# Layer-1 recurrence: the pair products of a block issued by the Vector engine instead of GpSimd

## The chip, the cores and the metric

The kernel runs on one core of a Trainium2 chip. A core has five engines with instruction streams of their own that meet only through semaphores: TensorE (PE in the rows, its weight loads PEld), the Vector engine (DVE), the Scalar engine (ACT), GpSimd (POOL) and the Sync engine (SP), which here only issues transfers. The metric is the device time of one execution in microseconds.

## The reference

The program is a two-layer decoder on `x` of shape 4 x 512 x 128. Only the first part of layer 1 matters here: a recurrence over 512 tokens, for each of 4 x 16 heads, with a state `S` of 8 x 8 numbers.

```
def step(S, ins):
    r_t, w_t, k_t, v_t, a_t, b_t = ins
    Sa = jnp.einsum('bhvk,bhk->bhv', S, a_t)
    S = S * jnp.exp(w_t)[:, :, None, :] + Sa[..., None] * b_t[:, :, None, :] + v_t[..., None] * k_t[:, :, None, :]
    o = jnp.einsum('bhvk,bhk->bhv', S, r_t)
    return (S, o)
```

`r, w, k, v, a, b` are projections of the normed tokens (`a` and `b` scaled to unit length per head). The outputs `o` are normed per head, gated, projected and added to `x`. Ahead of it stand attention, cross attention and a routed feed-forward of layer 0; behind it cross attention and a routed feed-forward of layer 1.

## The kernel before, in words

**Layout.** For the recurrence the 128 partitions hold 4 batches x 16 heads x 2 halves of the rows of `S` (4 of its 8 rows each), so one instruction advances all heads. Two tokens are taken in one step: with products of the two tokens' vectors prepared ahead, `S` two tokens on follows from `S` by four Vector instructions. The 512 tokens are 256 steps. They are cut into 4 tiles (`c`) of 64 steps, a tile into 4 blocks (`blk`, 0 to 15 in all, `k = blk % 4` within the tile) of 16 steps (`s`, 0 to 15).

**A step** (`dve_steps`) is a chain, each instruction behind the one before: L1032 multiplies the old state by three prepared rows (96 numbers a partition), L1035 sums two of the products over `k`, L1037 multiplies the sums by two rows (64), and L1040 adds four terms to the new state `hist[s]`.

**What is prepared for a block**, all in fp32, from `seqs` and `seq_v`, which a transfer brings per tile:
- `pool_pairs_a` (called pairs a below): six instructions, L978, L979, L981 and L984 with 256 numbers a partition and two inputs, and the copies L983 and L986 with 128. They read `seqs` at every second token, 8 bytes apart.
- `dve_dots`: L994, a sum of 512 numbers into 64, behind step 8 of the block before.
- `pool_pairs_b` (pairs b): L1003 and L1006 with 256 numbers, then L1008, L1011 and L1015 with 512 (`v` times `k` for both tokens, and their sum, one term of every step of the block). In L1008 and L1011 one input is read along `k` at a stride of 512 or 64 bytes and the other is a number repeated 8 times. L1006, L1011 and L1015 each wait for results of the same function.

**What is made of a block's states**, on GpSimd: `pool_products` (called the products: L1050 ahead of a wait for the block's last step, then L1055, L1060, L1061, L1063, L1065, L1068), then `dve_outputs` (L1077 on DVE, behind step 12 of the next block) and `pool_outputs` (L1086). All sizes are small, and all these inputs and outputs lie in SBUF.

**Order.** It is written out by hand. DVE's stream is the steps, with the work of other stages put between them at fixed token numbers (`dve_steps(dve, c, t0, t1)` in the main program): the norm of the next tile behind steps 2 and 7 of a tile, its mixes L882 behind steps 13 and 16, its unit lengths (two reciprocals L895 and two products L900) behind step 24, the output norm of the last tile later. GpSimd's stream is a loop over the blocks, in which it runs pairs a, the norm of the next tile (in the first block of tiles 0 to 2), the products of the block before, pairs b, and the outputs. Each buffer of a block exists twice. SP issues the transfers of `seqs` for tile `c + 1` once its unit lengths are stored.

Of the kernel before, what the change touches and what calls it, by code (L numbers as in the profile page):

```python
# [13 lines left out]
ALU = mybir.AluOpType  # L14
# [6 lines left out]
NT = T // P  # L21
# [10 lines left out]
HB, PB = 32, 16  # L32
LAG, NPR = 16, 8
NB = P // HB


def per(i, count, n):

    return i * count + n


def decoder(nc, io, out):
    with ExitStack() as ctx:
# [922 lines left out]
            t0 = (blk % NB) * HB  # L966
            return seq_v[:, (blk // NB) % 2, :, t0 + 1 - first:t0 + HB:2]

        def pool_pairs_a(pool, blk):

            buf = blk % 2
            two = [P, 2, DH, PB]
            pool.wait_ge(r.seq, per(blk // NB, 192, 192))
            if blk >= 2:

                pool.wait_ge(r.step, (blk - 1) * PB)
            kb = seq_of(blk, KB, 1)
            pool.tensor_tensor(dot_prod[:, buf, 0:2, :, :], kb, seq_of(blk, PLACE[A_], 0).unsqueeze(1).to_broadcast(two), ALU.mult)  # L978
            pool.tensor_tensor(dot_prod[:, buf, 2:4, :, :], kb, seq_of(blk, PLACE[R_], 1).unsqueeze(1).to_broadcast(two),  # L979
                               ALU.mult).then_inc(r.dprod, 1)  # L980
            pool.tensor_tensor(kb_w[:, buf, :, :, :], kb, seq_of(blk, PLACE[W_], 0).unsqueeze(1).to_broadcast(two), ALU.mult)  # L981

            pool.tensor_copy(by_state[:, buf, 0, :, :], seq_of(blk, PLACE[A_], 1))  # L983
            pool.tensor_tensor(by_state[:, buf, 1:3, :, :], seq_of(blk, slice(PLACE[A_], PLACE[W_] + 1), 0),  # L984
                               seq_of(blk, PLACE[W_], 1).unsqueeze(1).to_broadcast(two), ALU.mult)
            pool.tensor_copy(rows_kb[:, buf, 2, :, :], seq_of(blk, PLACE[B_], 0)).then_inc(r.wr, 1)  # L986

        def dve_dots(dve, blk):

# [4 lines left out]
            dve.tensor_reduce(dots[:, blk % 2, :, :], dot_prod[:, blk % 2, :, :, :].rearrange("p x k t -> p x t k"), AX.X,  # L994
                              ALU.add).then_inc(r.dots, 1)

        def pool_pairs_b(pool, blk):

            buf = blk % 2
            two = [P, 2, DH, PB]  # L1000
            pool.wait_ge(r.dots, blk + 1)
            pool.wait_ge(r.wr, blk + 1)
            pool.tensor_tensor(kb_dot[:, buf, :, :, :], dots[:, buf, 0:2, :].unsqueeze(2).to_broadcast(two),  # L1003
                               rows_kb[:, buf, 2, :, :].unsqueeze(1).to_broadcast(two), ALU.mult).then_inc(r.kbd, 1)
            pool.wait_ge(r.kbd, blk + 1)
            pool.tensor_tensor(rows_kb[:, buf, 0:2, :, :], kb_dot[:, buf, :, :, :], kb_w[:, buf, :, :, :], ALU.add).then_inc(r.rows, 1)  # L1006
            wide = [P, PB, I, DH]
            pool.tensor_tensor(vk[:, 1, :, :, :], v_of(blk, 0).rearrange("p i t -> p t i").unsqueeze(3).to_broadcast(wide),  # L1008
                               seq_of(blk, PLACE[K_], 0).rearrange("p k t -> p t k").unsqueeze(2).to_broadcast(wide), ALU.mult)
            pool.wait_ge(r.rows, blk + 1)  # L1010
            pool.tensor_tensor(vk[:, 0, :, :, :], v_of(blk, 1).rearrange("p i t -> p t i").unsqueeze(3).to_broadcast(wide),  # L1011
                               rows_kb[:, buf, 0, :, :].rearrange("p k t -> p t k").unsqueeze(2).to_broadcast(wide),
                               ALU.mult).then_inc(r.vkp, 1)
            pool.wait_ge(r.vkp, blk + 1)
            pool.tensor_tensor(terms[:, buf, :, 5, :, :], vk[:, 0, :, :, :], vk[:, 1, :, :, :], ALU.add).then_inc(r.vk, 1)  # L1015

        def dve_steps(dve, c, t0, t1):
# [52 lines left out]
        def dve_outputs(dve, blk):  # L1070
# [762 lines left out]
        def _(dve):  # L1833
# [46 lines left out]
            dve_outputs(dve, NT * NB - 1)  # L1880
# [42 lines left out]
        def _(pool):  # L1923
# [157 lines left out]
```

## Time and profile before

| what | us |
|---|---|
| median of 3 runs | 1922.98 |
| lowest and highest | 1917.44, 1931.04 |
| the profiled execution | 1917.93 |
| its span | 1916.1 |

All durations below come from the profiled execution. The span is the time from its first to its last recorded instruction, 1.8 us less than its time. Engines are busy for these shares of the span: PE 65%, PEld 34%, DVE 58%, ACT 30%, POOL 22%. In the page's 40 slices of the span (47.9 us each) the recurrence is slices 21 to 31: the row of DVE shows 8 or 9 tenths in the first ten of them, and that of PE 0 to 3. An instruction's duration in the trace includes the time in which it has started but stands still. Line numbers are those of the kernel before.

### The profile page before, as it was taken

Reading aid. Unit: us, or ns where it says so; the run is one execution under the profiler, and the core shown is the slowest. Engines: PE = TensorE matmul, PEld = TensorE weight load, DVE = VectorE, ACT = ScalarE, POOL = GpSimd, SP = SyncE. Lnnn points to the kernel's source line nnn. Section 1 sums busy time; section 2 is a strip of 40 time slices with the busy share of each in tenths; the row PEclk is TensorE's granted clock in tenths of the full one; section 3 lists DMA queues with packets and bytes.
Section 4 is the critical chain, followed back from the end, with each engine's and each line's share of the span. In section 5 each row is a group of like instructions: output and inputs, shape, how many; then the busy total and the mean of one; then the engine's idle time right before and its main releaser. Section 6 shows DMA issues by size and latency. Waiting matters only on the chain.

```text
span 1916.1 us, 21880 instructions
## 1 busy us (share of the span) xinstructions
PE 1242.0 (65%) x7620; PEld 644.2 (34%) x7620; DVE 1116.9 (58%) x3052; ACT 573.6 (30%) x1079; POOL 425.1 (22%) x565
## 2 busy tenths in 40 slices
PE   5999999999999799998120021031010466667887
PEld 2444444344433377776010000010000244453332
DVE  5666665665463122222289999999996344434553
ACT  0455655555455333332110010010000033332222
POOL 2232220000000000000144544534543022211222
PEclk7899999999899799999665565565555577665555
DMA  2000000000000200000403013031100221100000
GB/s 83 13 14 14 15 15 1 14 2 13 2 1 1 99 1 1 1 1 1 93 22 71 0 44 60 0 78 26 40 9 11 43 55 25 22 8 0 1 1 22
DMA packets 58849, 44.38 MB, mean 23 GB/s; under 512 B 8418, under 2 KB 54914, under 8 KB 58002
## 3 DMA queue, kind: packets, MB, share of 16 engines
q1 hardware_dynamic: 58490, 42.58, 9.5%
q8 instruction: 61, 1.00, 0.2%
q10 hardware_dynamic: 248, 0.40, 0.1%
q14 instruction: 50, 0.40, 0.1%
HBM read 28.14 MB, written 10.20 MB: 20 GB/s over the span
## 4 chain that ended last, share of the span: by engine, by line
DVE 29%; PE 23%; issue 5%; DMA 4%; POOL 3%; ACT 1%; SPq 1%; POOLq 0%; DVEq 0%; ACTq 0%
DVE terms L1037 6%; PE st_bank L756 6%; DVE terms L1032 6%; DVE hist L1040 5%; DVE sums L1035 3%; PE smax_bank L746 3%; PE st_bank L746 3%; PE st_bank L1479 3%; DMA q_stack<-scr_q 2%; POOL t L1393 1%; PE st_bank L1450 1%; DVE o_seq L1077 1%; PE smax_bank L1467 1%; DVE inv L895 1%; PE smax_bank L1442 1%
## 5 line engine op out<-in xcount | busy, mean ns | idle before, releaser
L458 PE MATMUL st_bank<-q_t,k_t 32*128 32x512 f32 (+4 forms) x1152 | 352.3, 571 | 7.0 <-ACT probs L626 5.8
L626 ACT ACTIVATE probs<-st_bank 128x512 f32<-128x512 f32 (+3 forms) x576 | 273.4, 526 | 223.4 <-PE st_bank L458 220.1
L438 PE MATMUL smax_bank<-k_t,q_t 32*128 32x512 f32 (+3 forms) x490 | 181.5, 577 | 6.3 <-DMA k_t<-qk_f 5.6
L458 PEld LDWEIGHTS st_bank<-q_t,k_t 32*128 32x128 f32 (+1 forms) x1152 | 120.7, 181 | 180.9 <-ACT probs L626 121.7
L708 PE MATMUL mix_bank<-ident,xn 128*128 128x128 f32 x32 | 9.4, 448 | 215.8 <-DVE xn L534 215.8
L651 POOL TENSOR_SCALAR sdev<-meanvar 128x4 f32<-128x4 f32 x24 | 5.5, 229 | 638.5 <-DVE meanvar L528 638.5
L438 PE MATMUL mix_bank<-k_t,q_t 32*128 32x512 f32 (+3 forms) x270 | 140.9, 603 | 0.0
L478 PE MATMUL pv_bank<-probs,v_aug 128*32 128x512 f32 (+4 forms) x1152 | 135.2, 541 | 2.6 <-ACT heads_T L638 1.8
L438 PE MATMUL st_bank<-k_t,q_t 32*128 32x512 f32 (+3 forms) x264 | 135.7, 595 | 0.1
L819 DVE SCALAR_TENSOR_TENSOR x_sb<-st_bank,gates,x_sb 128x128 f32<-128x128 f32 x128 | 36.0, 345 | 160.0 <-PE st_bank L756 160.0
L756 PEld LDWEIGHTS st_bank<-down,hidden 128*128 128x128 f32 x1024 | 119.9, 194 | 10.5 <-issue 10.5
L1037 DVE TENSOR_TENSOR terms<-sums,rows_kb 128x64 f32<-128x64 f32 x256 | 115.9, 453 | 8.7
L756 PE MATMUL st_bank<-down,hidden 128*128 128x128 f32 x1024 | 120.7, 277 | 0.0
L1032 DVE TENSOR_TENSOR terms<-hist,by_state 128x96 f32<-128x96 f32 x255 | 109.7, 430 | 8.4
L568 DVE TENSOR_REDUCE mx<-smax_bank 128x1 f32<-128x512 f32 x127 | 84.1, 686 | 47.9 <-PE smax_bank L438 24.2
L1104 PE MATMUL smax_bank<-o_T,blk_mean 128*128 128x512 f32 x8 | 8.2, 1134 | 156.0 <-DMA o_T<-scr_o 119.8
L1040 DVE TENSOR_REDUCE hist<-terms 128x32 f32<-128x128 f32 x256 | 94.8, 370 | 8.8
L676 POOL TENSOR_SCALAR_AFFINE_SELECT probs<-probs 128x256 f32<-128x256 f32 x128 | 52.7, 412 | 158.8 <-ACT probs L626 158.8
L708 PEld LDWEIGHTS mix_bank<-ident,xn 128*128 128x128 f32 x32 | 5.8, 195 | 219.5 <-DVE xn L534 208.7
L904 ACT ACTIVATE xs<-mix_bank 128x512 f32<-128x512 f32 x4 | 2.4, 597 | 236.0 <-PE mix_bank L708 236.0
L1135 ACT ACTIVATE o_sq<-o_cen 128x512 f32<-128x512 f32 x4 | 2.5, 630 | 230.6 <-DVE o_cen L1115 230.6
L846 ACT ACTIVATE hidden<-smax_bank 128x512 f32<-128x512 f32 x64 | 37.9, 597 | 112.0 <-PE smax_bank L746 112.0
(334 smaller groups left out, 2658.0 us busy)
## 6 DMA issues: line engine op xcount, KB each, us to landing
seqs<-scr_seq SPq DMA_DIRECT2D x40, 256.0 KB, 6.7
scr_seq<-dense SPq DMA_DIRECT2D x24, 256.0 KB, 2.3
q_stack<-scr_q SPq DMA_DIRECT2D x24, 128.0 KB
rope<-in_rope SPq DMA_DIRECT2D x2, 1024.0 KB, 5.8
q_t<-qk_f SPq DMA_DIRECT2D x32, 64.0 KB, 2.1
up<-in_up SPq DMA_DIRECT2D x1, 2048.0 KB, 8.3
down<-in_down SPq DMA_DIRECT2D x1, 2048.0 KB, 12.8
scr_q<-parts SPq DMA_DIRECT2D x4, 384.0 KB, 2.5
```

The costliest lines, as they stand in the source:

```text
L438: m = pe.matmul(to[:, 0:w], q_t[at, g, qt * P:(qt + 1) * P], k_t[at, g, 0:w], start=True, stop=True)
L458: pe.matmul(score_banks[u % 3][0:kn, 0:T - q0], k_t[at, g, k0:k0 + kn], q_t[at, g, q0:T], start=True, stop=True).then_inc(a.st, 1)
L478: m = pe.matmul(pv_bank[32 * j:32 * j + 32, q0:T], v_aug[0:kn, kt, 4 * g + j, :], probs[0:kn, (2 * v + j // 2) % NPR, j % 2, 0:T - q0], st ...
L568: dve.tensor_reduce(mx[:, G % 2, qt, j:j + 1], src, AX.X, ALU.max).then_inc(a.mx_done, 1)
L626: act.activation(probs[0:kn, q % NPR, k, 0:T - q0], score_banks[u % 3][0:kn, 0:T - q0], ACT.Exp).then_inc(a.ex, 1)
L746: pe.matmul(ring[k % 4], up0[:, e, n * P:(n + 1) * P], x0_T[:, c % 2, :], start=True, stop=True).then_inc(f.up, 1)
L756: m = pe.matmul(y_bank[e % 2][:, b * P:(b + 1) * P], hidden[:, e % 2, n, b * P:(b + 1) * P], down0[:, e, n, :], start=(n == 0), stop=(n == ...
L1032: dve.tensor_tensor(terms[:, buf, s, 0:3, :, :], prev.unsqueeze(1).to_broadcast([P, 3, I, DH]), by_state[:, buf, :, :, s].unsqueeze(2).to_ ...
L1035: dve.tensor_reduce(sums[:, buf, s, :, :], terms[:, buf, s, 0:2, :, :], AX.X, ALU.add).then_inc(r.sum, 1)
L1037: dve.tensor_tensor(terms[:, buf, s, 3:5, :, :], sums[:, buf, s, :, :].unsqueeze(3).to_broadcast([P, 2, I, DH]), rows_kb[:, buf, 1:3, :, s ...
L1040: dve.tensor_reduce(hist[:, buf, s, :, :], terms[:, buf, s, 2:6, :, :].rearrange("p x i k -> p i k x"), AX.X, ALU.add).then_inc(r.step, 1)
L1479: m = pe.matmul(y_bank[(e + 1) % 2][:, b * P:(b + 1) * P], h2_bf[0:HP[k], e % 2, k, b * P:(b + 1) * P], down1[0:HP[k], k, e, :], start=(k ...
```

## The change

The Vector engine issues what GpSimd issued as pairs a and pairs b. The instructions, their operands, their semaphores and their buffers stay as they are; only the engine and the places differ. For block `blk + 1` pairs a stand behind step 4 of block `blk`, the dots behind step 6 (before: 8), pairs b behind step 8. For block 0 all three stand ahead of the first step. The products and the outputs stay on GpSimd, whose loop now holds only them, the norm and the tile's difference `xx`. `dve_outputs` is now called `dve_summed`, unchanged. Up to L1040 the changed kernel has the same line numbers, in the functions of the recurrence behind it they are 5 higher.

```diff
-        def pool_pairs_a(pool, blk):
+        def dve_pairs_a(dve, blk):
...
-            pool.tensor_tensor(dot_prod[:, buf, 0:2, :, :], kb, seq_of(blk, PLACE[A_], 0).unsqueeze(1).to_broadcast(two), ALU.mult)
+            dve.tensor_tensor(dot_prod[:, buf, 0:2, :, :], kb, seq_of(blk, PLACE[A_], 0).unsqueeze(1).to_broadcast(two), ALU.mult)
...
-        def pool_pairs_b(pool, blk):
+        def dve_pairs_b(dve, blk):
...
-                if s == 8 and blk + 1 < NT * NB:
-                    dve_dots(dve, blk + 1)
+                if blk + 1 < NT * NB:
+                    if s == 4:
+                        dve_pairs_a(dve, blk + 1)
+                    if s == 6:
+                        dve_dots(dve, blk + 1)
+                    if s == 8:
+                        dve_pairs_b(dve, blk + 1)
                 if s == 12 and blk:
-                    dve_outputs(dve, blk - 1)
+                    dve_summed(dve, blk - 1)
...
+            dve_pairs_a(dve, 0)
             dve_dots(dve, 0)
+            dve_pairs_b(dve, 0)
...
-            pool_pairs_a(pool, 0)
-            pool_pairs_b(pool, 0)
             for blk in range(NT * NB):
                 c, k = blk // NB, blk % NB
-                ahead = blk + 1 < NT * NB
-                if ahead:
-                    pool_pairs_a(pool, blk + 1)
                 if k == 0 and c + 1 < NT:
                     pool_norm(pool, c + 1, r)
                 if blk:
                     pool_products(pool, blk - 1)
-                if ahead:
-                    pool_pairs_b(pool, blk + 1)
-                if blk:
                     pool_outputs(pool, blk - 1)
```

On the Vector engine, in block 0, behind step 4 and step 6 (a row without a sign stands in both kernels):

```order
 L1037 TENSOR_TENSOR terms<-sums,rows_kb 128x64
 L1040 TENSOR_REDUCE hist<-terms 128x32
...
+L978 TENSOR_TENSOR dot_prod<-seqs 128x256
+L979 TENSOR_TENSOR dot_prod<-seqs 128x256
+L981 TENSOR_TENSOR kb_w<-seqs 128x256
+L983 COPY by_state<-seqs 128x128
+L984 TENSOR_TENSOR by_state<-seqs 128x256
+L986 COPY rows_kb<-seqs 128x128
...
+L994 TENSOR_REDUCE dots<-dot_prod 128x64
 L1032 TENSOR_TENSOR terms<-hist,by_state 128x96
```

Six instructions now stand in the chain of steps behind step 4; the one of line 994 moved two steps forward. In the same way the five of pairs b now stand behind step 8.

On GpSimd, in a block that is not a tile's first, the stream from one block's outputs to the next (before, then after):

```order
-L1086 TENSOR_TENSOR o_seq<-o_seq,o_more 128x4x16
-L978 TENSOR_TENSOR dot_prod<-seqs 128x256
...
-L986 COPY rows_kb<-seqs 128x128
-L1050 TENSOR_TENSOR first_r<-seqs 128x128
-L1055 TENSOR_TENSOR o_prod<-hist,seqs 128x16x32
...
+L1091 TENSOR_TENSOR o_seq<-o_seq,o_more 128x4x16
+L1055 TENSOR_TENSOR first_r<-seqs 128x128
+L1060 TENSOR_TENSOR o_prod<-hist,seqs 128x16x32
+L1065 TENSOR_TENSOR o_prod<-hist,first_r 128x32
```

The six instructions of pairs a, which stood ahead of a block's products, are gone, and so are the five of pairs b behind them; the product `first_r` now follows the outputs, and the product from `hist` stands first behind the block's last step.

## Rows read from the trace of the kernel before

**Rows 1.** The page: busy time and instructions of each engine.

```profile
PE 1242.0 (65%) x7620; PEld 644.2 (34%) x7620; DVE 1116.9 (58%) x3052; ACT 573.6 (30%) x1079; POOL 425.1 (22%) x565
```

**Rows 2.** Engines by stretch: recurrence, block 12, last block (start:end, length, busy).

```profile
960.00:1471.00 511.00, 68.01 (x126) 29.38 (x126) 472.38 (x1147) 29.67 (x42) 230.78 (x298) 0.54 0.15 33
1354.75:1383.24 28.49, 0.00 (x0) 0.00 (x0) 26.27 (x67) 0.00 (x0) 14.67 (x19) 0.50 0.04 9
1446.65:1471.25 24.60, 0.00 (x0) 0.00 (x0) 22.45 (x65) 0.00 (x0) 4.96 (x8) 0.50 0.00 0
```

**Rows 3.** Instructions of two lines, whole kernel: min/median/max ns.

```profile
L1032 DVE TENSOR_TENSOR terms<-hist,by_state x255: 285/320/1640, 962.1 to 1469.9; 128x96 f32<-128x96 f32 x128
L1037 DVE TENSOR_TENSOR terms<-sums,rows_kb x256: 265/266/1368, 961.1 to 1470.6; 128x64 f32<-128x64 f32 x128
```

**Rows 4.** Groups by line and shape, DVE (busy us, mean ns, idle before).

```profile
L1037 DVE TENSOR_TENSOR terms<-sums,rows_kb 128x64 f32<-128x64 f32 x256 | 115.9, 453 | 8.7
L1032 DVE TENSOR_TENSOR terms<-hist,by_state 128x96 f32<-128x96 f32 x255 | 109.7, 430 | 8.4
L1035 DVE TENSOR_REDUCE sums<-terms 128x8 f32<-128x64 f32 x256 | 56.4, 220 | 8.8
...
L1122 DVE TENSOR_TENSOR o_n<-o_cen,o_inv 128x512 f32<-128x512 f32 x4 | 2.8, 693 | 0.1
...
L1600 DVE TENSOR_TENSOR res<-full,parts 128x308 f32<-128x308 f32 x1 | 0.5, 478 | 0.0
...
L1598 DVE CAST parts<-full 128x512 bf16<-128x512 f32 x1 | 0.4, 426 | 0.0
...
L1598 DVE CAST parts<-full 128x308 bf16<-128x308 f32 x1 | 0.3, 320 | 0.0
```

**Rows 5.** Timeline of block 7 (start us, us), DVE and POOL, with the dots.

```profile
1206.19 0.37 DVE L1040 TENSOR_REDUCE hist<-terms 128x32 f32<-128x128 f32 x1
1206.47 0.99 DVE L994 TENSOR_REDUCE dots<-dot_prod 128x64 f32<-128x512 f32 x1
1207.38 0.31 DVE L1032 TENSOR_TENSOR terms<-hist,by_state 128x96 f32<-128x96 f32 x1
...
1209.04 1.54 POOL L1008 TENSOR_TENSOR vk<-seq_v,seqs 128x512 f32<-128x512 f32 x1
1209.55 1.16 DVE L1037 TENSOR_TENSOR terms<-sums,rows_kb 128x64 f32<-128x64 f32 x1
```

**Rows 6.** Timeline at the start of the last block, DVE and POOL.

```profile
1446.15 0.37 DVE L1040 TENSOR_REDUCE hist<-terms 128x32 f32<-128x128 f32 x1
1446.60 1.52 POOL L1055 TENSOR_TENSOR o_prod<-hist,seqs 128x512 f32<-128x512 f32 x1 [3.82 <-DVE hist L1040]
1446.65 1.64 DVE L1032 TENSOR_TENSOR terms<-hist,by_state 128x96 f32<-128x96 f32 x1
...
1448.58 1.36 DVE L1037 TENSOR_TENSOR terms<-sums,rows_kb 128x64 f32<-128x64 f32 x1
```

**Rows 7.** Busy time of L1037 alone in the last block.

```profile
1446.65:1471.25 24.60, 5.56 (x16) 0.50 0.00 0
```

**Rows 8.** Busy time of L1032 alone in the last block.

```profile
1446.65:1471.25 24.60, 6.43 (x16) 0.50 0.00 0
```

**Rows 9.** Timeline, DVE: mixes L882 of a tile, first alone, then beside pairs a.

```profile
985.36 2.07 DVE L882 SCALAR_TENSOR_TENSOR xi<-xx,mix,xs 128x512 f32<-128x512 f32 x3
...
993.10 2.88 DVE L882 SCALAR_TENSOR_TENSOR xi<-xx,mix,xs 128x512 f32<-128x512 f32 x3
```

**Rows 10.** Timeline: block 0's preparation, and the first step.

```profile
950.56 0.83 POOL L978 TENSOR_TENSOR dot_prod<-seqs 128x256 f32<-128x256 f32 x1 [42.71 <-DMA seqs<-scr_seq]
...
959.92 0.92 DVE L1032 TENSOR_TENSOR terms<-state,by_state 128x96 f32<-128x96 f32 x1 [6.70 <-POOL terms L1015]
```

**Rows 11.** Timeline, DVE: unit lengths of tile 0 and of tile 1.

```profile
930.11 1.22 DVE L900 TENSOR_TENSOR dense<-smax_bank,inv 128x512 f32<-128x512 f32 x2
...
1017.38 1.22 DVE L900 TENSOR_TENSOR dense<-smax_bank,inv 128x512 f32<-128x512 f32 x2
```

More of the change, by code:

```diff
@@ L967, in v_of @@
             return seq_v[:, (blk // NB) % 2, :, t0 + 1 - first:t0 + HB:2]
-        def pool_pairs_a(pool, blk):
+        def dve_pairs_a(dve, blk):
             buf = blk % 2
             two = [P, 2, DH, PB]
-            pool.wait_ge(r.seq, per(blk // NB, 192, 192))
+            dve.wait_ge(r.seq, per(blk // NB, 192, 192))
             if blk >= 2:
-                pool.wait_ge(r.step, (blk - 1) * PB)
+                dve.wait_ge(r.step, (blk - 1) * PB)
             kb = seq_of(blk, KB, 1)
-            pool.tensor_tensor(dot_prod[:, buf, 0:2, :, :], kb, seq_of(blk, PLACE[A_], 0).unsqueeze(1).to_broadcast(two), ALU.mult)
-            pool.tensor_tensor(dot_prod[:, buf, 2:4, :, :], kb, seq_of(blk, PLACE[R_], 1).unsqueeze(1).to_broadcast(two),
+            dve.tensor_tensor(dot_prod[:, buf, 0:2, :, :], kb, seq_of(blk, PLACE[A_], 0).unsqueeze(1).to_broadcast(two), ALU.mult)
+            dve.tensor_tensor(dot_prod[:, buf, 2:4, :, :], kb, seq_of(blk, PLACE[R_], 1).unsqueeze(1).to_broadcast(two),
                                ALU.mult).then_inc(r.dprod, 1)
-            pool.tensor_tensor(kb_w[:, buf, :, :, :], kb, seq_of(blk, PLACE[W_], 0).unsqueeze(1).to_broadcast(two), ALU.mult)
-            pool.tensor_copy(by_state[:, buf, 0, :, :], seq_of(blk, PLACE[A_], 1))
-            pool.tensor_tensor(by_state[:, buf, 1:3, :, :], seq_of(blk, slice(PLACE[A_], PLACE[W_] + 1), 0),
+            dve.tensor_tensor(kb_w[:, buf, :, :, :], kb, seq_of(blk, PLACE[W_], 0).unsqueeze(1).to_broadcast(two), ALU.mult)
+            dve.tensor_copy(by_state[:, buf, 0, :, :], seq_of(blk, PLACE[A_], 1))
+            dve.tensor_tensor(by_state[:, buf, 1:3, :, :], seq_of(blk, slice(PLACE[A_], PLACE[W_] + 1), 0),
                                seq_of(blk, PLACE[W_], 1).unsqueeze(1).to_broadcast(two), ALU.mult)
-            pool.tensor_copy(rows_kb[:, buf, 2, :, :], seq_of(blk, PLACE[B_], 0)).then_inc(r.wr, 1)
+            dve.tensor_copy(rows_kb[:, buf, 2, :, :], seq_of(blk, PLACE[B_], 0)).then_inc(r.wr, 1)
         def dve_dots(dve, blk):
@@ L995, in dve_dots @@
                               ALU.add).then_inc(r.dots, 1)
-        def pool_pairs_b(pool, blk):
+        def dve_pairs_b(dve, blk):
             buf = blk % 2
             two = [P, 2, DH, PB]
-            pool.wait_ge(r.dots, blk + 1)
-            pool.wait_ge(r.wr, blk + 1)
-            pool.tensor_tensor(kb_dot[:, buf, :, :, :], dots[:, buf, 0:2, :].unsqueeze(2).to_broadcast(two),
+            dve.wait_ge(r.dots, blk + 1)
+            dve.wait_ge(r.wr, blk + 1)
+            dve.tensor_tensor(kb_dot[:, buf, :, :, :], dots[:, buf, 0:2, :].unsqueeze(2).to_broadcast(two),
                                rows_kb[:, buf, 2, :, :].unsqueeze(1).to_broadcast(two), ALU.mult).then_inc(r.kbd, 1)
-            pool.wait_ge(r.kbd, blk + 1)
-            pool.tensor_tensor(rows_kb[:, buf, 0:2, :, :], kb_dot[:, buf, :, :, :], kb_w[:, buf, :, :, :], ALU.add).then_inc(r.rows, 1)
+            dve.wait_ge(r.kbd, blk + 1)
+            dve.tensor_tensor(rows_kb[:, buf, 0:2, :, :], kb_dot[:, buf, :, :, :], kb_w[:, buf, :, :, :], ALU.add).then_inc(r.rows, 1)
             wide = [P, PB, I, DH]
-            pool.tensor_tensor(vk[:, 1, :, :, :], v_of(blk, 0).rearrange("p i t -> p t i").unsqueeze(3).to_broadcast(wide),
+            dve.tensor_tensor(vk[:, 1, :, :, :], v_of(blk, 0).rearrange("p i t -> p t i").unsqueeze(3).to_broadcast(wide),
                                seq_of(blk, PLACE[K_], 0).rearrange("p k t -> p t k").unsqueeze(2).to_broadcast(wide), ALU.mult)
-            pool.wait_ge(r.rows, blk + 1)
-            pool.tensor_tensor(vk[:, 0, :, :, :], v_of(blk, 1).rearrange("p i t -> p t i").unsqueeze(3).to_broadcast(wide),
+            dve.wait_ge(r.rows, blk + 1)
+            dve.tensor_tensor(vk[:, 0, :, :, :], v_of(blk, 1).rearrange("p i t -> p t i").unsqueeze(3).to_broadcast(wide),
                                rows_kb[:, buf, 0, :, :].rearrange("p k t -> p t k").unsqueeze(2).to_broadcast(wide),
                                ALU.mult).then_inc(r.vkp, 1)
-            pool.wait_ge(r.vkp, blk + 1)
-            pool.tensor_tensor(terms[:, buf, :, 5, :, :], vk[:, 0, :, :, :], vk[:, 1, :, :, :], ALU.add).then_inc(r.vk, 1)
+            dve.wait_ge(r.vkp, blk + 1)
+            dve.tensor_tensor(terms[:, buf, :, 5, :, :], vk[:, 0, :, :, :], vk[:, 1, :, :, :], ALU.add).then_inc(r.vk, 1)
         def dve_steps(dve, c, t0, t1):
@@ L1068, in pool_products, with dve_summed @@
             pool.tensor_tensor(o_more[:, buf, 2, :, :], o_more[:, buf, 0, :, :], o_more[:, buf, 1, :, :], ALU.add).then_inc(r.omore, 1)
-        def dve_outputs(dve, blk):
+        def dve_summed(dve, blk):
             c, t0 = blk // NB, (blk % NB) * HB
@@ L1879, in _ @@
                 dve_steps(dve, c, 92, P)
-            dve_outputs(dve, NT * NB - 1)
+            dve_summed(dve, NT * NB - 1)
             dve_out1_center(dve, NT - 1)
```

## The prediction

> **What bounds the kernel now.** I read the page by engine first, then the stretch of the recurrence, then the chain inside a step, then one block that has almost none of the work that moves.
>
> Over the whole span no engine is full [rows 1], but this average mixes stages. From 960 to 1471 us, the recurrence, the Vector engine is busy for 472.4 of 511.0 us, GpSimd for 230.8 and TensorE for 68.0 [rows 2]. The rest of DVE's time is the gaps between dependent instructions: L1037, L1035 and L1032 each stand idle about 0.034 us before one (8.7 us over 256) [rows 4]. So DVE's stream is the path, and whatever is put on it is paid in full. GpSimd is not late: only the first step waits for it [rows 10], apart from about half a microsecond a tile for `xx`.
>
> But GpSimd's work is not free today. L1037 takes 266 ns in the median and up to 1368, L1032 320 and up to 1640 [rows 3]; their means are 453 and 430 ns [rows 4]. The long ones lie beside instructions of GpSimd: in block 7 an L1037 of 1.16 us stands through the L1008 of GpSimd, which began 0.51 us earlier [rows 5], and in the last block an L1032 takes 1.64 us beside L1055, which began 0.05 us before it [rows 6]. Instructions with one input do not stretch so: the L1035 averages 220 ns over all 256 steps [rows 4]. I call the time above the median a collision. All collisions of these two lines sum to 115.9 - 256 x 0.266 = 47.8 us for L1037, and to 109.7 + 0.9 (the first step's, [rows 10]) - 256 x 0.320 = 28.7 us for L1032: **76.5 us**. The change takes a part of this away and puts instructions on the path. The question is which is more.
>
> **What it adds: eleven instructions a block.** None of them is on DVE in the trace of before, so each is priced by its nearest row.
> - Two inputs in SBUF, read in sequence: 478 ns for 308 numbers and 693 for 512 [rows 4], so 1.054 ns a number, and 424 ns for 256. I take this for L978, L979, L981, L984, L1003 and L1006, and 0.69 us for L1015.
> - Copies of 128: the two casts cost 320 ns for 308 and 426 for 512 [rows 4], so 0.52 ns a number and 0.23 us each.
> - L1008 and L1011 have 512 numbers, one input read at a large stride and the other repeated. The nearest rows are L1037 (64 numbers, 266 ns) and L1032 (96, 320 ns), of just that kind: 1.69 ns a number, so 0.266 + 448 x 0.00169 = 1.02 us each. The lower bound is 0.69 us, the price in sequence.
> - An instruction that waits for nothing new begins 0.09 us before the end of the one ahead, and the next 0.08 us before its end: L994, 0.99 us long, lengthens its step by only 0.79 us [rows 5]. A dependent one begins 0.034 us after.
>
> Pairs a: 4 x 0.424 + 2 x 0.23 = 2.15 us, less 7 overlaps of 0.08 and the one gap that goes: 1.56 us. Pairs b: 0.42 + 0.42 + 1.02 + 1.02 + 0.69 = 3.57 us, with four overlaps, two dependent starts and the gap that goes: 3.30 us. That is 4.86 us a block, for the 15 blocks behind the first **+72.9 us**. The dots cost what they did; they only move by two steps.
>
> The stride of pairs a is where row and rule differ. The rows show that a stride of 64 bytes costs (1.69 against 1.05 ns a number); no row has 8 bytes on DVE. By the price of the strided rows L978, L979, L981 and L984 would be 0.59 us each and the copies perhaps 0.05 us dearer, +0.76 us a block, +11 us in all. I take the price in sequence, since 8 bytes are nearer to 4 than to 64, and keep the other as an end of the range.
> The Trainium skill (SBUF — State Buffer, on the two separate sides of SBUF) says that a read pays for each 16-byte line in which it does not hit at least twice. By that rule 8 bytes are free, 64 and 512 are not, and the sum would stand without the +11.
>
> **What it takes away.** What the products and the outputs alone cost can be read off the last block, whose successor needs no pairs. There L1037 sums to 5.56 us, 1.30 above 16 x 0.266, and L1032 to 6.43, 1.31 above 16 x 0.320 [rows 7, 8]: 2.61 us of collisions. After the change every block from 1 to 15 has the stream of GpSimd that this one has: `first_r` done early, then the products at once behind the last step. 15 x 2.61 = 39.2 us stay, and 76.5 - 39.2 = **-37.3 us**. This is less than the share that lies beside pairs a and b, because the products then meet two instructions from the block's first on. In the blocks that begin tiles 1 and 2 the norm still holds the products back, so that they end beside pairs a behind step 4; these have two inputs like the steps and stand in for them in the collision, so I count nothing.
>
> Three mixes L882 of each tile took 2.88 us beside pairs a, and 2.07 alone [rows 9]: 3 tiles x 0.81 = **-2.4 us**.
>
> **Ahead of the first step** GpSimd began at 950.56 and the step at 959.92 [rows 10]. On DVE the same work, the dots included, is 2.15 + 0.99 + 3.57 us, less nine overlaps and plus three dependent starts: 6.1 us, so **-3.3 us**.
>
> **Waits that are new.** Pairs a wait for the next tile's `seqs`, and behind them stand all steps. The first tile needed 19.2 us from the end of its unit lengths to the first use [rows 10, 11]. Those of the next tile end at 1018.6, behind step 24, and pairs a come behind step 52: 28 steps of at least 1.3 us. Covered; if the transfer were 20 us late, it would show at most once a tile. The dots wait for the products of the block before last, whose end lies steps earlier. `xx` is made behind the outputs as before.
>
> **Sum:** 72.9 - 37.3 - 2.4 - 3.3 = +29.9 us. A check by blocks: the last block lasts 24.60 us [rows 2]; with the dots (0.79), the pairs (4.86) and the 0.10 us that its start waits beyond a usual gap [rows 6] an ordinary one would last 30.35, against 28.49 for block 12 [rows 2]: +1.86 us, 15 times +28. On the profiled execution, 1917.9 us, the sum gives 1948; the median of the runs, 1923.0, lies 5 us above it and would give 1953. I say **1950**.
>
> **The rivals.**
> - *Cheap strides, +10 to +19 us, 1928 to 1937.* L1008 and L1011 cost 0.69 us (-9.8 us), and at a block's start DVE comes first, so that L1032 runs free and only L1037 stands behind L1055 (about -0.3 us a block, -5 us). For it: the two starts are only 0.05 us apart [rows 6]. Against: L1037 and L1032 show the strided price 500 times. Chance 0.15.
> - *Dear strides, +40 to +51 us, 1958 to 1969.* Pairs a pay the strided price (+11), or L1008 and L1011 pay for both of their inputs (+9.8 more). Chance 0.15.
> - *The products stop colliding, so that the kernel is faster.* With less queued, GpSimd would leave the way free between its instructions, and the 39.2 us would go as well: 29.9 - 39.2 = -9 us, 1909; with the cheap strides -24 us, 1894. It decides for faster once less than 9 us of the 39.2 stay. Against it stands the last block, where just this little is queued and both instructions are hit in full [rows 6]. Chance 0.05.
> - *The change buys nothing on either side*, because another wait of DVE for GpSimd opens, or the runs scatter (1917 to 1931 before): within 1%, chance 0.03.
>
> The Trainium skill (SBUF — State Buffer, on the two sides) calls the port pair of GpSimd and DVE an exclusive lock: who starts first holds it for the whole instruction, and the other stands still. By that rule the collision at a block's start depends on who is first, which is the first rival's -5 us; rows 6 agree as far as they go, L1032 ends only behind L1055.
>
> **How the numbers follow.** About 1% is what a measurement of this kernel can tell from no change, here 19 us. The forecast, +20 to +39 us, has 0.62. Slower by over 1%: it and the dear strides, 0.62 + 0.15 = 0.77, and 0.01 of the cheap ones: 0.78. Within 1%: the rest of the cheap strides, the last rival, and 0.01 of the faster one: 0.18. Faster by over 1%: 0.04. The range goes from 1934 (cheap strides, upper part) to 1968 (dear strides); what lies outside is about 0.2.
>
> **What would show it.** In the profile of the changed kernel L1008 and L1011 on DVE average near 1.02 us (0.69 or 1.35 otherwise), L978 and L979 near 0.42 (0.59 otherwise); L1037 and L1032 together lie about 39 us above 256 medians, with one L1032 and one L1037 of over 1.3 us at each block's start; an ordinary block lasts 30.3 us; the first step begins 6.1 us after the first L978; DVE does not idle before a later L978. The prediction is wrong if the collisions fall below 25 us, if the pairs cost under 4.2 us a block, or if blocks without pairs of a tile's other work last under 29 us.

## The result, and the profile after

The changed kernel takes 1945.48 us (median of 4 runs, 1941.63 to 1950.50), the kernel before 1921.22 (4 runs). The ratio of the two is **1.012, 95% interval [1.0071, 1.0169]**: slower by 24 us, with an interval of about 10 us on either side, which contains 1%. The forecast was +30 us and 1950.

By engine, as [rows 1], on the page of the changed kernel:

```profile
PE 1248.6 (64%) x7620; PEld 646.7 (33%) x7620; DVE 1152.8 (59%) x3228; ACT 572.9 (30%) x1079; POOL 270.6 (14%) x389
```

DVE has 176 more instructions (11 for each of 16 blocks) and only 36 us more of busy time; GpSimd has lost 154 us. The next lines are the stretch of the recurrence and block 12, as the first two of [rows 2]:

```profile
960.00:1497.60 537.60, 75.53 (x126) 31.35 (x126) 499.44 (x1288) 29.32 (x42) 84.76 (x132) 0.53 0.15 31
1376.10:1406.33 30.23, 0.00 (x0) 0.00 (x0) 28.02 (x77) 0.00 (x0) 5.00 (x9) 0.50 0.04 9
```

Block 12 lasts 30.23 us against 28.49, and GpSimd works in it for 5.00 us instead of 14.67. The groups of DVE in the recurrence (busy us, mean ns, idle before), to be held against [rows 4]:

```profile
L1032 DVE TENSOR_TENSOR terms<-hist,by_state 128x96 f32<-128x96 f32 x255 | 98.1, 385 | 7.5
...
L1037 DVE TENSOR_TENSOR terms<-sums,rows_kb 128x64 f32<-128x64 f32 x256 | 84.6, 330 | 8.8
...
L1008 DVE TENSOR_TENSOR vk<-seq_v,seqs 128x512 f32<-128x512 f32 x16 | 17.3, 1079 | 0.0
L1011 DVE TENSOR_TENSOR vk<-seq_v,rows_kb 128x512 f32<-128x512 f32 x16 | 16.4, 1028 | 0.0
L1015 DVE TENSOR_TENSOR terms<-vk 128x512 f32<-128x512 f32 x16 | 11.1, 692 | 0.6
...
L978 DVE TENSOR_TENSOR dot_prod<-seqs 128x256 f32<-128x256 f32 x15 | 8.1, 539 | 0.0
```

Of the two lines of a step L1032 has lost 12 us and L1037 31. Above 256 times their medians (0.320 and 0.266 us) now lie 16.5 us each, 33.0 together, where it was 76.5. The mean of L978 hides two kinds; its line over all 16 shows the median (min/median/max ns):

```profile
L978 DVE TENSOR_TENSOR dot_prod<-seqs x16: 414/416/1342, 947.6 to 1445.9; 128x256 f32<-128x256 f32 x16
```

The time ahead of the first step, and the end of the last one, as [rows 10]:

```profile
947.60 0.42 DVE L978 TENSOR_TENSOR dot_prod<-seqs 128x256 f32<-128x256 f32 x1 [19.51 <-DMA seqs<-scr_seq]
...
953.76 0.32 DVE L1032 TENSOR_TENSOR terms<-state,by_state 128x96 f32<-128x96 f32 x1
...
1497.26 0.37 DVE L1040 TENSOR_REDUCE hist<-terms 128x32 f32<-128x128 f32 x1
```

**A measure for what follows.** From the start of the first L978 to the end of the last step (1470.85 + 0.37 in the trace of before) the kernel before takes 520.66 us and the changed one 550.03. The edits of this study lie in this stretch (but for the clearing of `o_prod` in e1 and the products of the last block in e2), and whole runs scatter by more than most of them move. So each experiment is read by this stretch of its profile ("the stretch" below) and by the ratio of its runs. There is one profile of each kernel. How well two of them agree is seen in the last block, whose steps meet the same work in before, changed, e3, e4, e5, e6, e9 and e10: from the end of the block ahead to its own end it lasts 24.70 or 24.71 us in all eight. Medians and ratios of the table are of fast runs; one run of e9 (3774.5 us) and one of e11 (1948.5 us) were slow and are left out.

| kernel | first L978 at | stretch | to before | median | ratio to before, 95% |
|---|---|---|---|---|---|
| before | 950.56 | 520.66 | | | |
| changed | 947.60 | 550.03 | +29.4 | 1945.5 | 1.012 [1.007, 1.017] |
| e1_no_products | 967.85 | 515.66 | -5.0 | 1918.6 | 0.996 [0.992, 1.000] |
| e2_all_on_dve | 952.22 | 553.42 | +32.8 | 1950.2 | 1.018 [1.009, 1.026] |
| e3_pairs_b_on_dve | 952.05 | 540.43 | +19.8 | 1939.8 | 1.009 [1.005, 1.013] |
| e4_pairs_a_on_dve | 947.04 | 534.69 | +14.0 | 1932.4 | 1.007 [1.003, 1.011] |
| e5_timed | 952.23 | 509.16 | -11.5 | 1909.5 | 0.994 [0.991, 0.998] |
| e6_timed_norm | 971.64 | 512.98 | -7.7 | 1910.7 | 0.995 [0.992, 0.999] |
| e7_memsets | 965.85 | 516.33 | -4.3 | one run | |
| e8_products_timed | 952.07 | 533.41 | +12.8 | one run | |
| e9_all_held | 963.98 | 504.58 | -16.1 | 1914.9 | 0.995 [0.991, 0.998] |
| e10_norm_moved | 970.51 | 501.81 | -18.9 | 1903.1 | 0.991 [0.987, 0.994] |
| e11_early | 967.37 | 505.82 | -14.8 | 1905.6 | 0.993 [0.989, 0.997] |

### The profile page after: what moved, and what is told of

It is laid out like the page before. It is cut to its first block, busy times and chain, and to the rows that moved or that the text cites. A ratio compares the mean times of both kernels' runs of the same rounds, so it can differ in the third digit from the quotient of the medians.

```text
span 1939.7 us, 21880 instructions
## 1 busy us (share of the span) xinstructions
PE 1248.6 (64%) x7620; PEld 646.7 (33%) x7620; DVE 1152.8 (59%) x3228; ACT 572.9 (30%) x1079; POOL 270.6 (14%) x389
## 4 chain that ended last, share of the span: by engine, by line
DVE 30%; PE 23%; issue 6%; DMA 3%; POOL 2%; ACT 1%; SPq 1%; POOLq 0%; DVEq 0%; ACTq 0%
PE st_bank L756 6%; DVE terms L1032 5%; DVE terms L1037 4%; DVE hist L1040 4%; DVE sums L1035 3%; PE smax_bank L746 3%; PE st_bank L746 3%; PE st_bank L1484 3%; DMA q_stack<-scr_q 1%; POOL t L1398 1%; PE st_bank L1455 1%; DVE o_seq L1082 1%; PE smax_bank L1472 1%; DVE inv L895 1%; DVE vk L1008 1%
## 5 line engine op out<-in xcount | busy, mean ns | idle before, releaser
L1032 DVE TENSOR_TENSOR terms<-hist,by_state 128x96 f32<-128x96 f32 x255 | 98.1, 385 | 7.5
L1040 DVE TENSOR_REDUCE hist<-terms 128x32 f32<-128x128 f32 x256 | 94.4, 369 | 8.7
L1037 DVE TENSOR_TENSOR terms<-sums,rows_kb 128x64 f32<-128x64 f32 x256 | 84.6, 330 | 8.8
```

## The experiments

The theory is that of the prediction: what stands in DVE's stream is paid in full, and what runs on GpSimd is paid by two-input DVE instructions that stand until a GpSimd instruction ends. The rivals deny one half or the other.

**e1_no_products: what the remaining collisions are worth.** From the changed kernel:

```diff
-            pool.tensor_tensor(o_prod[:, buf, :, 1, :, :], hist[:, buf, :, :, :], ...
...
-            pool.tensor_tensor(o_prod[:, buf, 1:PB, 0, :, :], hist[:, buf, 0:PB - 1, :, :], by[:, 1:PB], ALU.mult)...
...
+            pool.memset(o_prod[:, :, :, :, :, :], 0.0)   # once, ahead of the recurrence
```

> The changed kernel with the two large products of every block left out: L1060 (o_prod from hist and r) and L1066 (o_prod from hist and first_r); GpSimd clears o_prod once instead, so the layer-1 outputs are not those of the reference. The small L1065 stays. Theory (what is left of the loss is paid back by collisions of two-input DVE instructions with GpSimd instructions on SBUF): L1037 and L1032 fall from 33 us above their medians to under 5, pairs a behind step 4 of blocks 4 and 8 fall back to 0.42 us each (another 5 us), nothing on DVE is removed, so the kernel is 33 to 38 us faster than the changed one, 1905 to 1912, and faster than the kernel before. Rival (the long L1032 and L1037 at a block's start come from the waits of a block's first step, not from what GpSimd does): the 1.6 and 1.4 us stay, and the time stays at 1945.

The stretch fell by 34.4 us against the changed kernel, although nothing was taken from DVE. The two lines of a step in it:

```profile
L1032 DVE TENSOR_TENSOR terms<-hist,by_state 128x96 f32<-128x96 f32 x255 | 81.9, 321 | 7.5
L1037 DVE TENSOR_TENSOR terms<-sums,rows_kb 128x64 f32<-128x64 f32 x256 | 71.2, 278 | 8.7
```

With the first step's, L1032 sums to 82.22 us, 0.3 above its medians, and L1037 to 71.17, 3.1 above. The first step of a block still has its waits and takes 0.39 us for L1032 instead of 1.64. The rival falls. The ratio points the same way with more scatter: 0.996 [0.992, 1.000] of the kernel before, where the changed kernel has 1.012.

**e2_all_on_dve: the last of GpSimd moved too.**

```diff
-        def pool_products(pool, blk):
+        def dve_products(dve, blk):
...
+                if s == 2 and blk:
+                    dve_products(dve, blk - 1)
                 if s == 12 and blk:
                     dve_summed(dve, blk - 1)
+                    dve_added(dve, blk - 1)
```

> The changed kernel with the products (behind step 2 of the next block) and the sum into the outputs on DVE too, so that GpSimd does nothing in the recurrence but the norms and xx. Theory: eight more instructions a block, two of them near 1.0 us (strided), six of 0.2 to 0.3, in all 3.4 us less overlaps, about 2.9 us; they take away the last collisions (33 + 5 us, 2.5 us a block) and some microseconds behind the last step. Within 8 us of the changed kernel on either side, 1938 to 1953, with no L1032 or L1037 above 0.35 us. Rival (an instruction costs DVE its full length wherever it stands, and collisions are small): +43 us on the changed kernel, near 1988.

+3.4 us in the stretch against the changed kernel. The steps are at their floor and the products cost what the strided rows say:

```profile
L1032 DVE TENSOR_TENSOR terms<-hist,by_state 128x96 f32<-128x96 f32 x255 | 80.9, 317 | 7.0
L1037 DVE TENSOR_TENSOR terms<-sums,rows_kb 128x64 f32<-128x64 f32 x256 | 68.0, 266 | 8.7
...
L1063 DVE TENSOR_TENSOR o_prod<-hist,seqs 128x512 f32<-128x512 f32 x16 | 16.4, 1025 | 0.0
```

Means equal medians now: no collision is left. L1063 has `hist` in sequence and only the other input at a stride (512 bytes), and it costs the strided price too, 1.02 us: it is the stride that costs, and not the repeated input that L1008 and L1011 have besides. For the products the two engines cost about the same, and so the rival of full length without a refund falls.

**e3_pairs_b_on_dve and e4_pairs_a_on_dve: one part of the change each.** From the kernel before (for block 0 the part that moves stands ahead of the first step):

```diff
+                    dve_pairs_b(dve, blk + 1)      # e3, behind the dots of step 8
...
-                    pool_pairs_b(pool, blk + 1)
```

```diff
+                if s == 4 and blk + 1 < NT * NB:   # e4
+                    dve_pairs_a(dve, blk + 1)
...
-                    pool_pairs_a(pool, blk + 1)
```

> The kernel before with only pairs b on DVE, behind the dots of step 8; pairs a stay on GpSimd. Theory: 15 x 3.30 us added, 31 us of collisions beside L1003 to L1015 removed, 2 us ahead of the first step: +16 us on the kernel before, 1937. Rival (the strided L1008 and L1011 are the whole loss): +24 us, all that the change cost. Rival (the two parts need each other, since the gain lies in an empty GpSimd): more than +24.

> The kernel before with only pairs a on DVE, behind step 4; pairs b stay on GpSimd. Theory: 15 x 1.56 us added, 14 us of collisions beside L978 to L986 and 2 us of the mixes removed, 5 us more collisions of the products, which now stand first in a block, 1 us less ahead of the first step: +12 us on the kernel before, 1933, and together with pairs b alone the sum gives the change. Rival (pairs a cost nothing, the strides of pairs b are all): 0.

+19.8 and +14.0 us in the stretch, forecast +16 and +12: both are losses, so neither the strides alone nor pairs a for nothing. Together they give 33.8, 4.4 more than the change. In e3 the first step begins 9.35 us behind the first L978, as before (9.36), where 2 us were expected to go: GpSimd's pairs a for the next block now run beside DVE's pairs b. Done together the two parts spare each other this: ahead of the first step the two runs save 1.0 us between them and the change 3.2. That is half of the 4.4; the rest is spread over the blocks and not explained. It speaks mildly for moving both or none.

**e5_timed: cover instead of moving.** From the kernel before, GpSimd's two products wait for a product of a certain step:

```diff
+            if timed:                                       # not for blocks 2, 6, 10 and 14
+                pool.wait_ge(r.outer, (blk - 1) * PB + 9)   # L1037 of step 8
+            pool.tensor_tensor(vk[:, 1, :, :, :], ...       # L1008 of before, now ahead of L1003
...
+            if between:
+                between()                                   # xx of the next tile
+            if timed:
+                pool.wait_ge(r.outer, (blk - 1) * PB + 13)  # L1037 of step 12
...
             pool.tensor_tensor(vk[:, 0, :, :, :], ...       # L1011 of before
```

The pairs of blocks 2, 6 and 10 are made in the blocks with the reciprocals (1, 5 and 9). The edit moves one thing more: the tile's difference `xx` is made between L1006 and L1011 and not behind the outputs. The two waits of DVE for it, 0.53 us each in both kernels of the study, are gone in e5 and in all later runs built on it, and that is 1.1 us of what they gain.

> The kernel before (all pairs on GpSimd) with two long products of pairs b held back until DVE is about to run work with one input: L1008 waits for the product L1037 of step 8 and so lies beside L1040 and the dots L994, L1011 waits for that of step 12 and lies beside L1040 and the sum L1077; not in the blocks whose pairs b lie beside the reciprocals. Theory (a collision is the time for which a two-input DVE instruction waits for the end of a GpSimd instruction, so it goes where DVE has one-input work to do meanwhile): each of the two gives back 0.5 us in 12 blocks, -12 us on the kernel before in the stretch of the recurrence (520.7 us from its first L978 to the end of its last step). Rival (GpSimd slows whatever DVE does): 0, with a longer L994 and L1077.

-11.5 us, and the runs are faster than before: 0.994 [0.991, 0.998]. The timeline around step 12 of a block (L1018 is L1011 of before, L1084 is L1077, L1047 is L1040, L1039 is L1032):

```profile
1368.65 0.37 DVE L1047 TENSOR_REDUCE hist<-terms 128x32 f32<-128x128 f32 x1
1368.69 1.45 POOL L1018 TENSOR_TENSOR vk<-seq_v,rows_kb 128x512 f32<-128x512 f32 x1 [3.43 <-DVE terms L1044]
1368.93 1.21 DVE L1084 TENSOR_REDUCE o_seq<-o_prod 128x128 f32<-128x1024 f32 x1
1370.06 0.31 DVE L1039 TENSOR_TENSOR terms<-hist,by_state 128x96 f32<-128x96 f32 x1
```

A GpSimd instruction of 1.45 us runs beside DVE, and nobody waits: the sum keeps its 1.21 us, and the next two-input instruction its 0.31. But the three blocks beside the reciprocals became longer (38.3 to 38.8 us, 37.1 to 37.6 before). Pairs are held back in 11 blocks, not 12, and ten of these became 1.4 to 1.7 us shorter where 1.0 was expected. So the total came near the forecast of -12 by errors that cancel.

**e6_timed_norm: a failure.** The norm's reciprocal was to cover pairs b in three more blocks (6, 10 and 14), and so neither L1008 nor L1011 is held back there.

```diff
-                dve_steps(dve, c, 60, 76)
+                dve_steps(dve, c, 60, 82)
                 if before:
                     dve_out1_norm(dve, c - 1)
```

> The kernel of e5_timed with the output norm of the tile before (its reciprocal takes 3.35 us) moved from behind step 5 to behind step 8 of a tile's third block, beside the whole of pairs b, which are not held back there. Theory: another 2.5 us in each of 3 tiles, -18 to -20 us on the kernel before in the recurrence, -1% in time. Rival (GpSimd slows whatever DVE does): 0.

-7.7 us instead of -18 to -20, 3.8 worse than e5. The timeline behind the dots of block 6 (L1127 is the reciprocal, L1129 the norm's first product; L1018 and L1022 are L1011 and L1015 of before):

```profile
1192.90 3.34 DVE L1127 RECIPROCAL o_inv<-o_sd 128x512 f32<-128x512 f32 x1
1193.07 0.72 POOL L1009 TENSOR_TENSOR kb_dot<-dots,rows_kb 128x256 f32<-128x256 f32 x1 [6.76 <-DVE dots L994]
1193.86 0.72 POOL L1012 TENSOR_TENSOR rows_kb<-kb_dot,kb_w 128x256 f32<-128x256 f32 x1
1194.66 1.44 POOL L1018 TENSOR_TENSOR vk<-seq_v,rows_kb 128x512 f32<-128x512 f32 x1
1196.18 1.26 POOL L1022 TENSOR_TENSOR terms<-vk 128x512 f32<-128x512 f32 x1
1196.28 1.71 DVE L1129 TENSOR_TENSOR o_n<-o_cen,o_inv 128x512 f32<-128x512 f32 x1
```

The reciprocal does cover three instructions. The fourth begins 0.10 us ahead of the norm's product, which takes 1.71 us instead of the 0.69 of [rows 4]. And L1008 is missing from this list: put first in the function and not held here, it had run long before, among the steps.

**e9_all_held and e10_norm_moved: both faults mended.** e9 is built on e5, e10 on e9 with the norm moved as in e6 and L1011 not held beside it.

```diff
-            if timed:
+            if blk:                                         # e9: L1008 of before held everywhere
                 pool.wait_ge(r.outer, (blk - 1) * PB + 9)
```

```diff
+            if last_held:                                   # e10: L1015 of before, where the norm covers L1011
+                pool.wait_ge(r.outer, (blk - 1) * PB + 13)
             pool.tensor_tensor(terms[:, buf, :, 5, :, :], ...
```

> The kernel of e5_timed with L1008 held back to step 8 in every block. In e5_timed it stood unheld in the three blocks whose pairs b lie beside the reciprocals, ran right behind the products and collided with steps: these blocks took 38.3 to 38.8 us against 37.2 to 37.6 before. Theory: they come back to 37.6 or below, 3.5 us less than e5_timed in the recurrence, 505.6 us against 520.7 before. Rival (what made them longer was the earlier load of GpSimd, wherever it stands): 509, as e5_timed.

> The kernel of e9_all_held with the output norm behind step 8 of a tile's third block, L1011 there not held (it lies beside the reciprocal of 3.35 us) and L1015 held to step 12, beside the sum L1077. Theory: what failed in e6_timed_norm was the unheld L1008, and L1011 running on into the two-input products of the norm; with both mended 3 us less than e9_all_held, 502.6 us in the recurrence. Rival (the norm costs more there than it covers): 506 to 510.

504.58 and 501.81 us in the stretch, forecast 505.6 and 502.6. The blocks beside the reciprocals are back at 37.1 to 37.6 us, and those with the norm went from 32.8 to 31.8 and 32.0. In e10 the norm of block 6 is no longer touched: L1011 (here L1019) lies under the end of the reciprocal, L1015 (L1025) beside the sum.

```profile
1190.08 1.44 POOL L1019 TENSOR_TENSOR vk<-seq_v,rows_kb 128x512 f32<-128x512 f32 x1
1191.61 0.69 DVE L1132 TENSOR_TENSOR o_n<-o_cen,o_inv 128x512 f32<-128x512 f32 x1
...
1198.48 1.27 POOL L1025 TENSOR_TENSOR terms<-vk 128x512 f32<-128x512 f32 x1 [6.96 <-DVE terms L1047]
1198.66 1.21 DVE L1087 TENSOR_REDUCE o_seq<-o_prod 128x128 f32<-128x1024 f32 x1
```

**e10_norm_moved beats both kernels**: 1903.1 us, 0.991 [0.987, 0.994] of the kernel before.

**e7_memsets: does a GpSimd instruction that reads nothing collide?** From the changed kernel:

```diff
-            pool.tensor_tensor(o_prod[:, buf, :, 1, :, :], hist[:, buf, :, :, :], ...
+            pool.memset(o_prod[:, buf, :, 1, :, :], 0.0)
...
-            pool.tensor_tensor(o_prod[:, buf, 1:PB, 0, :, :], hist[:, buf, 0:PB - 1, :, :], by[:, 1:PB], ALU.mult)...
+            pool.memset(o_prod[:, buf, 1:PB, 0, :, :], 0.0)...
```

> The changed kernel with the two large products of GpSimd (L1060, L1066) replaced by memsets of the same outputs, which read nothing; the layer-1 outputs are not those of the reference. Each memset should take about 0.5 us. Theory (the collision is over reads of SBUF, as the Trainium skill has it in SBUF — State Buffer, on the two sides: a two-input DVE instruction stands only against a GpSimd instruction that reads SBUF): the L1032 at a block's start takes 0.32 us although a memset runs beside it, and the recurrence takes 516 us as without the products. Rival (any GpSimd instruction on SBUF holds it): that L1032 takes 0.8 us.

The start of a block in its timeline (L1060 and L1065 are the memsets):

```profile
1307.83 0.53 POOL L1060 MEMSET o_prod<- 128x512 f32 x1 [3.69 <-DVE hist L1040]
1307.90 0.32 DVE L1032 TENSOR_TENSOR terms<-hist,by_state 128x96 f32<-128x96 f32 x1
...
1308.51 0.27 DVE L1037 TENSOR_TENSOR terms<-sums,rows_kb 128x64 f32<-128x64 f32 x1
1308.52 0.50 POOL L1065 MEMSET o_prod<- 128x480 f32 x1
```

L1032 lies inside the memset and takes 0.32 us, as in all 256 steps of this run. 516.33 us in the stretch, like e1's 515.66. The rival falls. The Trainium skill (SBUF — State Buffer, "SBUF: two separate sides") says that a Vector instruction with two SBUF inputs meets the lock only against a GpSimd instruction that reads SBUF. This run agrees: 0.32 us beside the memset, 1.64 beside the product.

**e8_products_timed: the changed kernel with a cover.**

```diff
+            pool.wait_ge(r.outer, (blk + 1) * PB)           # L1037 of the block's last step
+            pool.wait_ge(r.step, (blk + 1) * PB - 1)
...
+            pool.tensor_tensor(o_prod[:, buf, 1:PB, 0, :, :], hist[:, buf, 0:PB - 1, :, :], by[:, 1:PB], ALU.mult)
...
+            pool.wait_ge(r.step, (blk + 1) * PB)
+            pool.tensor_tensor(o_prod[:, buf, :, 1, :, :], hist[:, buf, :, :, :], ...
...
-                if s == 12 and blk:
+                if s == PB - 1 and blk:
                     dve_summed(dve, blk - 1)
```

The two products have changed places, and GpSimd adds the outputs of a block one block later than in the changed kernel.

> The changed kernel with the two large products of a block in the other order, the one that needs only the states before the last (L1066) begun behind L1037 of step 15, and the sum L1082 of the block before moved from behind step 12 to behind step 15, so that L1066 lies beside L1040 and L1082, which have one input. Theory: one of the two collisions of a block's start goes, 1.1 us in each of 13 blocks, -15 us on the changed kernel in the recurrence (550.0 us there, so 535). Rival (GpSimd slows whatever DVE does, or both collisions merge into one): 550.

-16.6 us against the changed kernel, forecast -15. The collisions of L1032 fell from 16.5 to 0.8 us, those of L1037 stayed (15.5): one of the two at a block's start is gone. The 13 blocks like block 10 are each 1.1 to 1.5 us shorter, blocks 4 and 8 0.5 us longer.

**e11_early: which GpSimd instruction to cover.** e8's order put into e10, pairs b held only at their L1008.

```diff
+                    pool_products_early(pool, blk - 1)      # L1061 and L1060 of before
                 if ahead:
                     pool_pairs_a(pool, blk + 1)
```

> The kernel of e10_norm_moved with the large product that needs only the states before the last (L1061 of before) begun behind L1037 of step 15, ahead of pairs a, and the sum L1077 moved from behind step 12 to behind step 15 beside it; L1011 and L1015 are held nowhere. Theory: of the long GpSimd products L1061 has the dearest collision, 1.1 us, L1011 0.6; covering the one instead of the other gives another 5 to 8 us, 495 to 498 us in the recurrence, 23 to 26 below the kernel before and 1.2% in time. Rival (the cover is worth the same wherever it stands): 503.

505.82 us, 4.0 more than e10 instead of 5 to 8 less: the expectation failed. New waits of DVE are 4.9 us of it. This is the larger, in block 13:

```profile
1414.25 0.69 DVE L1134 TENSOR_TENSOR o_cen<-o_T,smax_bank 128x512 f32<-128x512 f32 x1 [4.45 <-PE smax_bank L1123]
```

The norm of the tile before waits for the transfer of that tile's outputs. Their last addition, which this edit puts off by a block and behind the held pairs b, ends 47.3 us behind the start of block 12, in e10 24.0. The other wait is 0.46 us in block 6.

The norm lost time too. L1015, held in e10, is not held here, and runs on into it (block 6; L1024 is L1015, L1141 and L1143 are the norm's):

```profile
1187.90 1.81 POOL L1024 TENSOR_TENSOR terms<-vk 128x512 f32<-128x512 f32 x1
1187.91 0.69 DVE L1141 TENSOR_TENSOR o_n<-o_cen,o_inv 128x512 f32<-128x512 f32 x1
1188.64 1.37 DVE L1143 TENSOR_SCALAR o_cen<-o_n,gn_w,gn_b 128x512 f32<-128x512 f32 x1
```

The norm's TENSOR_SCALAR (L1143 here) takes 0.55 us in e10. Over the three blocks with the norm this is 3.1 us.

What the exchange of covers is worth is seen by blocks. In blocks 2, 3, 7, 11 and 12, which have only steps, pairs and outputs, L1061 is covered in place of L1011, and they became 0.34 to 0.38 us longer (27.0 to 27.3 or 27.4): here the forecast gain of about 0.5 us did not come, and the expectation failed in its theory too. Where L1061 is covered without giving up L1011, time is won: 0.7 us in each of the three blocks beside the reciprocals, in which e10 does not hold L1011, and 1.45 us in the last block, which makes no pairs (24.70 to 23.25). The run changes several things at once, so that no total is a measure of the rival, that a cover is worth the same wherever it stands; it stays open.

## Why the prediction was right

**The path.** DVE's stream is the path: 550.03 - 520.66 = +29.4 us in the stretch, against a sum of +29.9. No wait for GpSimd or for `seqs` opened.

**The prices.** L1008, L1011: 1.02 forecast, 1.025 and 1.01 us measured where alone. L978, L979, L981, L984: 0.424, measured 0.42. The copies: 0.23, measured 0.22. L1015: 0.69. By the block, 30.23 (block 12) less 24.60, 0.79 and 0.10 leaves 4.74 us for the eleven, forecast 4.86. The strided price was therefore right for strides of 64 and 512 bytes and would have been wrong for 8; both strided rivals fall. The Trainium skill (SBUF — State Buffer, "SBUF: two separate sides") has reads at full speed as long as each 16-byte line is hit at least twice. The trace agrees: 0.42 us for 256 numbers at a stride of 8 bytes, and 1.02 us instead of 0.69 for 512 at 64 or 512 bytes.

**The collisions.** Forecast 39.2 us left, 2.61 in each of 15 blocks, measured 33.0 in the steps. The start of block 10, to be held against [rows 6]:

```profile
1309.37 0.37 DVE L1040 TENSOR_REDUCE hist<-terms 128x32 f32<-128x128 f32 x1
1309.82 1.51 POOL L1060 TENSOR_TENSOR o_prod<-hist,seqs 128x512 f32<-128x512 f32 x1 [3.70 <-DVE hist L1040]
1309.87 1.64 DVE L1032 TENSOR_TENSOR terms<-hist,by_state 128x96 f32<-128x96 f32 x1
...
1311.79 1.36 DVE L1037 TENSOR_TENSOR terms<-sums,rows_kb 128x64 f32<-128x64 f32 x1
```

It is the last block of before to the hundredth, with GpSimd again 0.05 us ahead. Of the 13 blocks like it each has such a pair. The remaining two, the first of tiles 1 and 2, are those for which the prediction made no correction, because pairs a would stand in for the steps. They do; behind step 4 of block 4:

```profile
1094.91 1.57 POOL L1060 TENSOR_TENSOR o_prod<-hist,seqs 128x512 f32<-128x512 f32 x1
...
1095.42 1.34 DVE L978 TENSOR_TENSOR dot_prod<-seqs 128x256 f32<-128x256 f32 x1
...
1096.85 1.61 POOL L1066 TENSOR_TENSOR o_prod<-hist,first_r 128x480 f32<-128x480 f32 x1
1097.09 1.65 DVE L981 TENSOR_TENSOR kb_w<-seqs 128x256 f32<-128x256 f32 x1
1098.42 0.52 POOL L1068 TENSOR_TENSOR o_more<-sums,dots 128x64 f32<-128x64 f32 x1
1098.67 0.36 DVE L983 COPY by_state<-seqs 128x128 f32<-128x128 f32 x1
```

The six instructions stretch by 2.6 us there, 5.2 in both blocks: 38.2 us with the steps. Two of the six are copies, with one input, and they stretch too: L983 0.36 us and L986 0.34, 0.22 alone. So the prediction's "instructions with one input do not stretch so", read from L1035 alone, does not hold for all of them; it cost the sum only 0.5 us.

**The small terms.** The preparation takes 6.16 us (forecast 6.1) and saves 3.2. The mixes L882 have a mean of 776 ns over 21 instead of the 860 of before, 1.8 us and not 2.4, because in two of the three tiles those behind step 13 now meet `first_r`. Missed altogether were 1.2 us in block 0, where L1008 and L1011 of pairs b met GpSimd's `xx` and `first_r` (1.87 and 1.33 us once). The misses go both ways: the pairs came 1.8 us cheaper than forecast and the collisions left 1.0, the mixes and block 0 cost 1.8 more. That the sum lies within 0.5 us of the stretch is in part luck; each term by itself holds to 2 us.

**The number.** The runs gave +24.3 us where the stretch has +29.4. The rest lies outside it: in the two profiles the recurrence began 3.0 us earlier and what follows took 2.8 us less (444.9 and 442.1 us to the end of the span), in code that is the same in both. That is about the scatter of the runs, and no run shows what made it. The forecast time lies 4.5 us above the measured median: 2 us are the step from the sum's 1948 to 1950, between the profiled execution and the median, and the rest is this scatter.

## What to carry to other kernels

Work on GpSimd beside a busy Vector engine is not free and not lost either: it costs the two-input instructions that it meets, and to a lesser degree copies and scalar operations; reductions and reciprocals kept their time beside it. Price both sides, the instructions in the stream by their nearest rows with the same stride, the collisions by the time above the median, and find a stretch in the profile of before that already has the new mix; here the last block gave the new block time to 0.4%. And look at when each GpSimd instruction runs before moving it: holding three GpSimd instructions back until DVE has a reduction or a reciprocal to do, with the norm moved to be such a cover, gave 19 us in the recurrence, while moving eleven instructions lost 29.

## What the runs showed of the hardware

A GpSimd memset beside a two-input Vector instruction costs it nothing, while a GpSimd product of the same output costs it up to 1.3 us (e7).

The Vector engine is not always the one that stands. At the start of block 12 in the kernel before, L1032 begins 0.01 us ahead of GpSimd's L978, and it is L978 that takes longer, 1.01 us instead of the 0.83 of [rows 10]:

```profile
1354.75 0.32 DVE L1032 TENSOR_TENSOR terms<-hist,by_state 128x96 f32<-128x96 f32 x1
1354.76 1.01 POOL L978 TENSOR_TENSOR dot_prod<-seqs 128x256 f32<-128x256 f32 x1 [3.53 <-DVE hist L1040]
```

No run was made to move the start of one against the other, so what the order is worth was not measured.

Instructions with one input are not all alike. Beside GpSimd the reductions keep their time (L1035 0.22 us in all 256 steps, the sum of 1024 numbers 1.21) and so do the reciprocals (3.34). The copies go from 0.22 to 0.36 us, and the norm's TENSOR_SCALAR from 0.55 to 1.37 (e11).

The scatter of the whole runs has a place. From 470 to 940 us, in layer 0, the mean granted clock of TensorE differs between executions of the same instructions. These lines are that stretch (PE, PEld, DVE, ACT and POOL busy, then clock and DMA) of the kernel before, of the changed one, of e1 and of e6, in this order:

```profile
470.00:940.00 470.00, 426.18 (x2492) 253.62 (x2490) 159.54 (x472) 186.88 (x323) 7.39 (x11) 0.92 0.05 17
```

```profile
470.00:940.00 470.00, 422.90 (x2470) 252.56 (x2466) 156.83 (x466) 184.97 (x319) 7.37 (x11) 0.92 0.06 18
```

```profile
470.00:940.00 470.00, 443.57 (x2490) 256.24 (x2488) 151.45 (x467) 185.14 (x320) 9.16 (x12) 0.89 0.04 13
```

```profile
470.00:940.00 470.00, 445.67 (x2514) 257.19 (x2512) 152.73 (x469) 185.87 (x323) 7.37 (x11) 0.89 0.04 13
```

At a granted clock of 0.92 the first L978 stands at 947.6 and 950.6 us, at 0.89 at 967.9 and 971.6. What decides which it is was not tried. The stretch of the recurrence, in which DVE is the path, does not follow this: e9 and e10 came to it late (964.0 and 970.5 us) and had the shortest stretches.
